# Graph attention in one pass: slots of a chunk sorted by node, and a segmented scan for the maxima

## The chip, the cores and the metric

The kernel runs on one core of a Trainium2 chip. The metric is the device time of one execution in microseconds. Five engines work side by side: TensorE (PE, with weight loads shown apart as PEld), VectorE (DVE), ScalarE (ACT), GpSimd (POOL) and SyncE (SP), which issues most plain DMAs.

## The reference

Two graph layers over N = 3125 nodes of 256 features and E = 50000 edges, each with a residual and a layer norm. The first layer is graph attention with 8 heads of 32. The second multiplies by 16 relation matrices each way. The change touches the first alone:

```python
h = (x @ W).reshape(n, HEADS, OUT_DIM)
a_src, a_dst = einsum(h, att_src), einsum(h, att_dst)
e = leaky_relu(a_src[src] + a_dst[dst], 0.2)      # an edge, or a node's loop to itself
m = segment_max(e, dst)
e = exp(e - m[dst])
out = segment_sum(h[src] * e, dst) / segment_sum(e, dst)
```

## The kernel before, in words

Nodes stand in 25 tiles of 128 rows. Two counting sorts (`positions`, `permute`) put the edges into 416 chunks of 128 slots, so that all edges of one chunk end in one node tile (`tile_of` holds the tile of each chunk, `lo1` the row in the tile of each slot). Slots within a chunk stand in no order. The sort by the other end (`spot1`, `load1`) goes out with 392 small indirect DMAs of POOL (`send`, L366) and is read back in the second layer (`order_in`).

The stages, in order of time:

1. **Set-up, sorts, x @ W.** The table `h_table` (264 words of h and a_src, and 12 words that hold a_src split into three bf16 parts) goes to DRAM.
2. **The pass for maxima**, one chunk after another: POOL gathers the 128 rows of a chunk from `h_table` (L362); PE turns the split a_src over (L594) and adds to it, by ten bf16 matmuls, a large negative number wherever a slot is not of a node (`values`); ACT makes the matrix of distances for that (`noh`, L421) and keeps the turned values (L431); DVE takes the maximum over the 128 slots for 128 nodes and 8 heads (`largest`, L915) and folds it into the table `M` at the chunk's tile (`keep`, L923). The number of the tile comes from a register that is loaded from memory four at a time (`loads`, L243, TENSOR_LOAD). SP stores the gathered rows to `fetched`.
3. **The attention pass**, four chunks (a group, G = 4) at a time: SP reads the rows back from `fetched`; DVE makes one-hot matrices slot by node (`onehot`), PE turns them (L630) and spreads each node's terms to its slots (`to_edges`, matmuls with `ADC`), DVE works out the logits in three small steps (`z_step`: L992, L742, L996), ACT takes exp (L449), DVE multiplies the rows by the weights (L1009), PE sums them by node in f32 (`sums`), and DVE adds the sum to the accumulator (`add_sum`, L981). An add lags the multiply by four chunks. POOL meanwhile does the 392 sends.
4. **The layer norm**, then the products with the first relation matrices (`job`), whose results ACT writes out to `y_table`. POOL's 416 gathers of these (`yring`, L362) wait until all are out.
5. **The second relation products** beside the chunks of the first direction, then the chunks of the second, then the last layer norm.

DVE, PE, ACT and POOL each follow their own program in written order. An instruction waits on semaphores for the others. In DVE's code `v(...)` makes the next instruction wait until this one has ended, by the semaphore `vs`. Helpers give many operations one line number: L739 is every tensor_scalar, L742 every scalar_tensor_tensor, L506 every matmul (L813, L816 and L548 in the changed kernel).

## Time and profile before

| what | value |
| --- | --- |
| median of 3 runs | 2858.61 us (2858.19 to 2859.31) |
| the profiled execution | 2857.43 us, its span 2855.6 us |
| busy share of the span | PE 86%, DVE 67%, POOL 56%, ACT 29% |
| mean granted clock of TensorE | 0.911 |
| set-up, sorts, x @ W | 0 to 320 us |
| pass for maxima | 322 to 888 us |
| attention pass | 900 to 1315 us |
| layer norm and first products | 1315 to 1725 us |
| second products with chunks | 1725 to 2260 us |
| second chunks, end | 2260 to 2856 us |

The busy shares are averages over stages that have different limits, so each stage has to be read for itself.

### The profile page before, as it was taken

The numbers are of one execution on the slowest core, as the hardware profiler recorded it, in microseconds if no ns is written. First come the engines' busy times: TensorE is split into PE (matmuls) and PEld (weight loads), VectorE is DVE, ScalarE is ACT, GpSimd is POOL, SyncE is SP. The second block draws the span as 40 slices with busy tenths as digits, with TensorE's granted clock in tenths as the row PEclk, the third lists the DMA queues.
The fourth block names the chain that finished last, engine by engine and source line by source line (L and its number), as shares of the span: only waits on it lengthen the run. The fifth ranks groups of instructions, "written<-read, shape, count | busy, mean of one in ns | idle before, by whom it ended". The sixth has DMA issues, their size and how long they took to land.

```text
span 2855.6 us, 50132 instructions
## 1 busy us (share of the span) xinstructions
PE 2457.7 (86%) x11184; PEld 1338.9 (47%) x11185; DVE 1906.8 (67%) x5572; ACT 822.1 (29%) x2227; POOL 1597.2 (56%) x1664
## 2 busy tenths in 40 slices
PE   5899799888887999996799999999999786778871
PEld 2433355555554555563344445555555443434330
DVE  6599799999998999997810003445454555555557
ACT  0399544444443333332233332222222100000000
POOL 2000377777677777777400006777777677777770
PEclk7899999999998999998899999999999778776675
DMA  1100477666665444444243335666666633333333
GB/s 60 50 0 0 158 226 227 214 209 208 210 210 118 143 143 143 144 143 130 90 151 147 149 149 181 207 205 202 204 203 204 146 102 105 105 105 105 104 103 61
DMA packets 182485, 411.48 MB, mean 144 GB/s; under 512 B 45842, under 2 KB 64644, under 8 KB 182404
## 3 DMA queue, kind: packets, MB, share of 16 engines
q1 hardware_dynamic: 109956, 242.35, 24.3%
q0 software_dynamic: 72448, 168.14, 23.7%
q8 instruction: 40, 0.66, 0.1%
q14 instruction: 41, 0.34, 0.0%
HBM read 239.56 MB, written 170.79 MB: 144 GB/s over the span
## 4 chain that ended last, share of the span: by engine, by line
PE 47%; issue 18%; DVE 14%; POOL 8%; DVEq 6%; DMA 5%; ACT 2%; ACTq 1%; POOLq 0%
PE PS L506 46%; POOL WR L362 7%; DMA WR<-y_table,rows_of 5%; DVEq L243 3%; DVE M L923 2%; DVE arena L915 2%; DVE X L742 1%; DVE arena L739 1%; DVE WR L1009 1%; DVE WR L739 1%; ACT arena L415 1%; DVEq L923 1%; DVE n L1043 1%; ACT arena L414 1%; PE PS L630 1%
## 5 line engine op out<-in xcount | busy, mean ns | idle before, releaser
L506 PE MATMUL PS<-WR,arena 128*128 128x512 f32 (+2 forms) x3216 | 1181.0, 493 | 50.1 <-ACT ACC L477 18.4
L362 POOL DMA_INDIRECT WR<-y_table,rows_of x832 | 790.0, 950 | 609.4 <-DMA y_table<-ACC 331.9
L506 PEld LDWEIGHTS PS<-WR,arena 128*128 128x128 f32 (+1 forms) x3216 | 494.3, 169 | 567.5 <-issue 300.1
L506 PE MATMUL PS<-WR 128*128 128x257 f32 (+2 forms) x1724 | 622.8, 474 | 146.8 <-DMA WR<-y_table,rows_of 98.6
L1100 DVE TENSOR_TENSOR ACC<-ACC,PS 128x257 f32 x816 | 345.9, 424 | 455.5 <-PE PS L506 437.6
L362 POOL DMA_INDIRECT WR<-h_table,idx x416 | 393.5, 946 | 456.8 <-DVEq L910 303.7
L506 PEld LDWEIGHTS PS<-WR 128*128 128x128 f32 (+2 forms) x1724 | 343.7, 220 | 473.8 <-DMA WR<-y_table,rows_of 322.1
L506 PE MATMUL PS<-arena 128*128 128x128 bf16 (+2 forms) x4260 | 470.7, 257 | 57.6 <-DVE arena L915 41.5
L915 DVE TENSOR_REDUCE arena<-PS 128x8 f32<-128x1024 f32 x416 | 505.8, 1220 | 11.8 <-PE PS L506 11.8
L366 POOL DMA_INDIRECT order_table<-load,spot x392 | 397.0, 1013 | 127.9 <-issue 127.9
L506 PEld LDWEIGHTS PS<-arena 128*128 128x128 bf16 (+1 forms) x4260 | 301.3, 101 | 209.5 <-issue 49.3
L739 DVE TENSOR_SCALAR WR<-spots,lo_of 128x128 f32<-128x128 f16 x832 | 254.1, 306 | 0.0
L477 ACT ACTIVATE WR<-PS 128x512 f32<-128x512 f32 x200 | 119.5, 597 | 404.7 <-PE PS L506 404.7
L431 ACT ACTIVATE arena<-PS 24x128 bf16<-24x128 bf16 x416 | 111.1, 267 | 330.2 <-PE PS L594 328.1
L465 ACT ACTIVATE stat<-stat 128x5 f32<-128x5 f32 x15 | 3.1, 210 | 665.2 <-DVEq L1053 665.2
L1083 DVE MEMSET WR<- 128x8 f32 x1 | 0.1, 65 | 285.3 <-ACT ACC L477 285.3
L981 DVE TENSOR_TENSOR ACC<-ACC,PS 128x264 f32 x416 | 176.0, 423 | 15.8 <-PE PS L506 12.4
L477 ACT ACTIVATE ACC<-PS 128x512 f32<-128x512 f32 x200 | 118.3, 598 | 218.2 <-PE PS L506 218.2
L1009 DVE TENSOR_TENSOR WR<-WR 128x256 f32<-128x256 f32 x416 | 174.5, 420 | 0.7 <-ACT WR L449 0.7
L421 ACT ACTIVATE arena<-spots,lo_of 128x128 bf16<-128x128 f16 x418 | 160.6, 384 | 6.7 <-DVEq L910 6.7
L739 DVE TENSOR_SCALAR WR<-iota,WR 128x416 f16<-128x416 f16 (+1 forms) x394 | 124.2, 315 | 1.6 <-PE PS L506 1.4
L506 PEld LDWEIGHTS PS<-ADC,arena 128*128 128x128 f32 x832 | 103.0, 194 | 41.6 <-issue 41.2
(167 smaller groups left out, 1497.5 us busy)
## 6 DMA issues: line engine op xcount, KB each, us to landing
fetched<-WR SPq DMA_DIRECT2D x104, 552.0 KB
WR<-fetched SPq DMA_DIRECT2D x104, 552.0 KB
y_table<-ACC SPq DMA_DIRECT2D x200, 256.0 KB, 2.0
y_table<-WR SPq DMA_DIRECT2D x200, 256.0 KB, 2.8
WR<-y_table,rows_of POOLq DMA_INDIRECT x832, 3.1
WR<-h_table,idx POOLq DMA_INDIRECT x416, 2.9
order_table<-load,spot POOLq DMA_INDIRECT x392
WR<-L_gnn_Wf SPq DMA_DIRECT2D x2, 2048.0 KB, 13.3
```

Source lines behind the costliest of these rows:

```text
L362: pool.indirect_dma_start(out=to, out_offset=None, in_=table, in_offset=bass.IndirectOffsetOnAxis(ap=column, axis=0)).then_inc(done, 16)
L366: pool.indirect_dma_start(out=order_table, out_offset=bass.IndirectOffsetOnAxis(ap=spot1[:, c:c + 1], axis=0), in_=load1[:, c:c + 1], in_o ...
L421: act.activation(noh[:, u % 4, :], spots[:, :], ACT.Abs, scale=-1.0, bias=lo1[:, ds(n, 1)]).then_inc(noh_ready, 1)
L431: act.activation(asT[0:3 * H, u % 2, :], PS[0:3 * H, 4 + u % 2, 0:P // 2].bitcast(bf16), ACT.Copy).then_inc(ast_ready, 1)
L477: act.activation(stage[d][:, j, :], PS[:, j % 4, :], ACT.Copy).then_inc(job_out, 1)
L506: return pe.matmul(*args, **kw)
L739: return dve.tensor_scalar(out, in_, s1, s2, op0, op1, **kw)
L915: dve.reduce_max(mx[:, u, :], PS[:, (u % 2) * 2:(u % 2) * 2 + 2, :].rearrange("p b (h e) -> p (b h) e", h=4), AX.X).then_inc(max_taken, 1)
L923: tt(m, m, mx[:, u, :], ALU.max).then_inc(vs, 1)
L981: tt(m, m, PS[:, 4 + u, 0:HW], ALU.add).then_inc(acc_taken, 1)
L1009: tt(to[:, 0:D].rearrange("p (h c) -> p h c", h=H), rows[:, 0:D].rearrange("p (h c) -> p h c", h=H), to[:, D:HW].rearrange("p (h o) -> p h ...
L1100: tt(m, m, PS[:, 4 + u, 0:Y], ALU.add).then_inc(y_taken, 1)
```

## The change

The pass for maxima is gone, and with it `values`, `noh`, the split a_src, the store to `fetched` and the read back. Each row is gathered once. The maximum is kept as a running one: 16 chunks make a block (26 blocks), and before a block is attended, its maxima are folded into `M`, and the shift of the softmax is made anew from `M`. A tile that runs over the border of two blocks has its accumulator multiplied by exp(old shift - new shift) (`rescale`).

The maxima of a block come from a segmented scan. For this the slots of every chunk are sorted by node, ties by slot. PE writes the key of each slot to all partitions (`keys`), ACT takes the sign of its distance to each slot's own key (`signs`), PE sums the signs to ranks (`counts`), DVE compares a row of numbers with the ranks, which is the order matrix (`places`), and PE multiplies the slots' payload by it (`ordering`). DVE decodes the sorted payload into rows, gather indices and keys (`decode_sorted`). This runs 15 groups ahead of the attention (LEAD). Per block, PE turns a_src of the 16 chunks over (`spread_block`), DVE scans along the slots and picks the last slot of each node (`largest`, eleven steps), PE brings these to the nodes (`best_of_nodes`), and DVE folds them into `M` (`keep`) and makes the shift (`shift`). DVE's pieces are written between the multiplies of the attention.

The ring of gathered rows holds two blocks. 80 of the 392 sends stay ahead of the gathers, and 312 follow them. An add now lags its multiply by two chunks. The loops of the passes are written out instead of being loops of the engines.

```diff
@@ SP
-            for g in range(T1 // G):
-                for u in range(G * (g % 4), G * (g % 4) + G):
-                    sp.wait_ge(gath_h[u], 16 * (g // 4 + 1))
-                sp.dma_start(fetched[g, :, :], four_rows(g % 4)).then_inc(kept[g % 4], 16)
...
@@ POOL
+            for c in range(BEFORE):
+                send(c)
+            pool.wait_ge(h_out, 16)
             for n in range(T1):
-                if n >= 4 * G and n % G == 0:
-                    pool.wait_ge(kept[n // G % 4], 16 * (n // (4 * G)))
-                    pool.wait_ge(turned, n - 4 * G + G + 8)
-                fetch(ring[:, n % (4 * G), :], h_table, idx1[:, n:n + 1], gath_h[n % (4 * G)])
+                b, u = n // BL, n % BL
+                if u == 0:
+                    pool.wait_ge(decoded, b + 1)
+                if b > 1 and u % G == 0:
+                    pool.wait_ge(hp_ready, 4 * G + n - 2 * BL + G)
+                fetch(ring[b % 2][:, u, :], h_table, idx1[:, n:n + 1], gath_h[G * (b % 2) + u // G])
+            for c in range(BEFORE, C0):
+                send(c)
@@ ACT
+            def source_terms(b):
+                for q in range(G):
+                    act.wait_ge(gath_h[G * (b % 2) + q], 64 * (b // 2 + 1))
...
+            for g in range(T1 // G):
+                b, q = g // G, g % G
+                if q == 3 and b + 1 < NB:
+                    act.wait_ge(fz_ready, b + 1)
+                    act.activation(fac[:, 1, :], fac[:, 0, :], ACT.Exp).then_inc(fac_ready, 1)
+                if g + LEAD < T1 // G:
+                    signs(g + LEAD)
+                if g + 2 < T1 // G:
+                    turned_onehots(g + 2)
+                if g + 1 < T1 // G:
+                    wide_onehots(g + 1)
+                    exps(g + 1)
+                if g + LEAD < T1 // G + 2:
+                    places(g + LEAD)
+                if q == 0 and b + 1 < NB:
+                    source_terms(b + 1)
@@ PE
+            def best_of_nodes(b):
+                pe.wait_ge(best_ready, b + 1)
+                pe.wait_ge(oh_ready, BL * b + BL)
+                for u in range(BL):
+                    last = mm(PS[:, 4, 25 * u:25 * u + 25], ohb[:, (BL * b + u) % (2 * BL), :], best[:, u, 0:25], start=True, stop=True)
...
+                for u in range(G):
+                    sums(g, u)
+                    if b + 1 < NB:
+                        if q == 0 and u == 3:
+                            spread_block(b + 1)
+                        if q == 1 and u == 0:
+                            turn_best(b + 1)
+                        if q == 2 and u == 0:
+                            best_of_nodes(b + 1)
@@ DVE
+            def keep(b):
+                dve.wait_ge(merged, b + 1)
+                tiles = None
+                for u in range(BL):
+                    if u % G == 0:
+                        tiles = loads(dve, mybir.EngineType.DVE, tile_of[0][0:1, BL * b + u:BL * b + u + G], NT - 1)
+                    if u > 1:
+                        dve.wait_ge(vs, S.now - 1)
+                    m = M[u % 2][:, ds(tiles[u % G], 1), :].rearrange("p a h -> p (a h)")
+                    noted(tt(m, m, cmv[:, u, :], ALU.max))
+                dve.wait_ge(vs, S.now)
+            def shift(b):
+                if b:
+                    dve.wait_ge(shifted, b)
+                v(tt(n0[:, :, :], M[0][:, :, :], M[1][:, :, :], ALU.max))
+                v(tt(n0[:, :, :], n0[:, :, :], a_dst, ALU.add))
+                stt(ADC[b % 2][:, :, H:2 * H], n0[:, :, :], 0.2, n0[:, :, :], ALU.mult, ALU.max).then_inc(shifted, 1)
...
+            def beside(b, q, u):
+                if q == 0 and u == 1 and b:
+                    rescale(b)
+                if b + 1 < NB:
+                    if q == 1 and u == 0:
+                        largest(b + 1, 0)
+                    if q == 1 and u == 2:
+                        largest(b + 1, 1)
+                    if q == 1 and u == 3:
+                        largest(b + 1, 2)
+                        largest(b + 1, 3)
+                        largest(b + 1, 4)
+                    if q == 2 and u == 0:
+                        largest(b + 1, 5)
+                        largest(b + 1, 6)
+                    if q == 2 and u == 2:
+                        largest(b + 1, 7)
+                    if q == 2 and u == 3:
+                        largest(b + 1, 8)
+                if q == 3 and b + 3 < NB:
+                    decode_sorted(b + 3, u)
+            def attend(g):
+                b, q = g // G, g % G
+                first = max(G * g - 2, 0)
+                tiles = loads(dve, mybir.EngineType.DVE, tile_of[0][0:1, first:G * g + 2], NT - 1)
+                dve.wait_ge(p_ready, g + 1)
+                for u in range(G):
+                    n = G * g + u
+                    if n > 1:
+                        add_sum(n - 2, tiles[n - 2 - first])
...
+                    if u and g + 1 < T1 // G:
+                        z_step(g + 1, u - 1)
+                    beside(b, q, u)
+                if q == 2 and b + 1 < NB:
+                    largest(b + 1, 9)
+                    largest(b + 1, 10)
+                    keep(b + 1)
+                    shift(b + 1)
+                if q == 3 and b + 3 < NB:
+                    decode_sorted(b + 3, 4)
+                if g + LEAD <= T1 // G:
+                    places(g + LEAD)
+                if g + 6 < T1 // G:
+                    for u in range(G):
+                        onehot(g + 6, u)
```

In what follows a block's four groups are called q0 to q3.

DVE, the seam between two groups. Before, the last small step of the logits is followed by four one-hots, the register load and the next group's first add and multiply:

```order
L739 TENSOR_SCALAR arena<-spots,lo_of 128x128
L739 ISA
L739 TENSOR_SCALAR arena<-spots,lo_of 128x128
L243 ISA
L243 TENSOR_LOAD maps
L977 REGISTER_ALU [waits p_ready]
L979 REGISTER_ALU [waits agg_done]
L981 ISA [waits acc_taken]
L981 TENSOR_TENSOR ACC<-ACC,PS 128x264
L1009 TENSOR_TENSOR WR<-WR 128x256
```

In the changed kernel, at the end of q2, the last three steps of `largest` and the first of the 16 updates of `M` (L1087) stand there (one register load ahead of each four updates):

```order
L1148 TENSOR_TENSOR arena<-arena,PS 128x32 [waits vs]
L1071 TENSOR_TENSOR arena<-arena,PS 128x128 [waits vs]
L1073 TENSOR_TENSOR arena<-arena,PS 128x128 [waits vs]
L1075 TENSOR_TENSOR arena<-arena 128x128 [waits vs]
L272 TENSOR_LOAD maps [waits merged]
L1087 ISA
L1087 TENSOR_TENSOR M<-M,arena 128x8
L1087 ISA
L1087 TENSOR_TENSOR M<-M,arena 128x8
L1087 ISA [waits vs]
L1087 TENSOR_TENSOR M<-M,arena 128x8
```

and after the sixteenth update the shift (L1094 to L816), the difference for `rescale` (L1103), the four order matrices (L813, arena to arena) and only then the one-hots and the next group's first add (L1134):

```order
L1094 TENSOR_TENSOR n<-M 128x200 [waits shifted,vs]
L1095 TENSOR_TENSOR n<-n,ACC 128x200 [waits vs]
L816 SCALAR_TENSOR_TENSOR ADC<-n 128x25x8 [waits vs]
L272 TENSOR_LOAD maps [waits fac_ready,shifted]
L1103 ISA
L1103 TENSOR_TENSOR fac<-ADC 128x8
L813 TENSOR_SCALAR arena<-arena 128x128 [waits ordered,collected]
L813 TENSOR_SCALAR arena<-arena 128x128 x3
L813 TENSOR_SCALAR arena<-spots,lo_of 128x128 [waits best_out,oh_wide,oht_ps] x4
L272 TENSOR_LOAD maps
L1134 ISA [waits acc_taken,agg_done,p_ready]
L1134 TENSOR_TENSOR ACC<-ACC,PS 128x264
```

So all of `keep` and `shift` now stands between the last multiply of q2 and the first of q3.

PE, one group in the attention pass. Before, the one-hots of a later group are turned and the four sums (128x264) follow:

```order
L630 MATMUL PS<-identb,arena 128x128 [waits oh_ready]
L630 MATMUL PS<-identb,arena 128x128 x3
L648 REGISTER_ALU [waits oh_wide]
L649 REGISTER_ALU [waits hp_ready]
L506 MATMUL PS<-WR,arena 128x264 [waits acc_taken]
L648 REGISTER_ALU
L649 REGISTER_ALU [waits hp_ready]
L506 MATMUL PS<-WR,arena 128x264 [waits acc_taken]
L648 REGISTER_ALU
```

In the changed kernel the four spreads of `to_edges` for the next group stand ahead of these (in q3 with a wait on the coming block's `shifted`), and between the turned one-hots and the sums stand `keys` (128x128), `counts` (128x1) and `ordering` (128x2), four each, and in q2, shown here, after the first sum the sixteen matmuls of `best_of_nodes` (128x25):

```order
L685 MATMUL PS<-identb,arena 128x128 [waits oht_ready,oh_ready]
L685 MATMUL PS<-identb,arena 128x128 x3
L548 MATMUL PS<-arena 128x128 [waits signed] x4
L548 MATMUL PS<-arena 128x1 [waits collected,signed] x4
L548 MATMUL PS<-idx,arena 128x2 [waits collected,sorting_ready]
L548 MATMUL PS<-idx,arena 128x2 x3
L548 MATMUL PS<-WR 128x264 [waits acc_taken,hp_ready,oh_wide]
L548 MATMUL PS<-arena 128x25 [waits oh_ready,best_ready]
L548 MATMUL PS<-arena 128x25 x15
L548 MATMUL PS<-WR 128x264 [waits acc_taken,hp_ready,oh_wide] x3
```

What moved: the sums of a group, which ran right behind the turned one-hots, now stand behind twelve small matmuls and what these wait for.

## Rows read from the trace of the kernel before

**Rows 1.** Windows: us; busy (x) of PE, PEld, DVE, ACT, POOL; granted clock; DMA.

```profile
322.00:888.00 566.00, 499.01 (x4576) 310.30 (x4576) 519.67 (x834) 232.35 (x832) 408.06 (x432) 0.99 0.71 217
900.00:1315.00 415.00, 392.94 (x2080) 247.58 (x2080) 393.77 (x1557) 140.99 (x313) 313.89 (x314) 0.98 0.47 137
2260.00:2800.00 540.00, 411.03 (x946) 209.22 (x946) 313.75 (x944) 0.00 (x0) 397.97 (x419) 0.72 0.39 103
```

**Rows 2.** Groups by line, VectorE, pass for maxima: busy, mean ns, idle before.

```profile
L915 DVE TENSOR_REDUCE arena<-PS 128x8 f32<-128x1024 f32 x416 | 505.8, 1220 | 11.8 <-PE PS L506 11.8
```

**Rows 3.** Timeline, VectorE, one group of the attention pass: start, duration, instruction.

```profile
1102.77 0.43 DVE L981 TENSOR_TENSOR ACC<-ACC,PS 128x264 f32 x1
...
1103.45 0.42 DVE L981 TENSOR_TENSOR ACC<-ACC,PS 128x264 f32 x1
...
1105.84 0.17 DVE L996 TENSOR_TENSOR arena<-arena,PS 128x32 f32<-128x32 f32 x1
1105.94 0.73 DVE L739 TENSOR_SCALAR arena<-spots,lo_of 128x128 bf16<-128x128 f16 x4
...
1106.60 0.43 DVE L981 TENSOR_TENSOR ACC<-ACC,PS 128x264 f32 x1
```

**Rows 4.** Timeline, PE: first the pass for maxima, then one attention group.

```profile
602.00 0.89 PEld L506 LDWEIGHTS PS<-arena 128*128 128x128 bf16 x10 [0.15 <-issue]
...
1102.95 1.06 PE L506 MATMUL PS<-ADC,arena 128*128 x8
...
1103.86 0.38 PE L630 MATMUL PS<-identb,arena 128*128 128x128 bf16 x4
...
1104.08 2.60 PE L506 MATMUL PS<-WR,arena 128*128 128x264 f32 x8
```

**Rows 5.** Register loads (min/median/max ns), then timeline of VectorE's table updates and 200-element steps.

```profile
L243 DVEq TENSOR_LOAD <-maps x417: 339/352/2117, 331.5 to 2794.2; - x139
...
603.50 0.17 DVE L923 TENSOR_TENSOR M<-M,arena 128x8 f32 x1 [0.40 <-DVE arena L915]
...
887.22 0.17 DVE L923 TENSOR_TENSOR M<-M,arena 128x8 f32 x1 [0.21 <-DVE M L923]
...
887.82 0.37 DVE L742 SCALAR_TENSOR_TENSOR ADC<-n 128x200 f32<-128x200 f32 x1
```

**Rows 6.** VectorE, steps of 128 elements in the set-up, and the scans there.

```profile
18.54 0.23 DVE L739 TENSOR_SCALAR WR<-iotaf 128x128 f32<-128x128 f32 x1
18.80 0.29 DVE L768 TENSOR_TENSOR spots<-iotaf,WR 128x128 f16<-128x128 f32 x1
...
L805 DVE TENSOR_TENSOR_SCAN WR<-arena,PS x2: 960/961/962, 34.9 to 75.3; 57x392 f32<-57x392 f32 x2
```

**Rows 7.** Groups by line, ScalarE, the two passes.

```profile
L421 ACT ACTIVATE arena<-spots,lo_of 128x128 bf16<-128x128 f16 x416 | 159.9, 384 | 0.0
```

**Rows 8.** Gathers' time to landing; POOL's gathers and sends in the timeline and by line.

```profile
WR<-h_table,idx POOLq DMA_INDIRECT x416, 2.9
...
322.90 0.95 POOL L362 DMA_INDIRECT WR<-h_table,idx  x1 [0.30 <-issue]
...
1724.83 0.99 POOL L362 DMA_INDIRECT WR<-y_table,rows_of  x1 [331.85 <-DMA y_table<-ACC]
...
L366 POOL DMA_INDIRECT order_table<-load,spot x392: 965/970/1935, 868.3 to 1391.9; - x196
```

**Rows 9.** Granted clock around a pause of PE, and five sums of the last chunks.

```profile
1405.00:1410.00 5.00, 1.90 (x3) 0.82 (x4) 4.19 (x18) 2.46 (x6) 0.00 (x0) 0.89 0.23 84
1410.00:1415.00 5.00, 5.00 (x10) 2.14 (x9) 4.74 (x12) 1.20 (x2) 0.00 (x0) 0.77 0.48 179
...
2426.08 6.17 PE L506 MATMUL PS<-WR 128*128 128x257 f32 x10 [0.51 <-DMA WR<-y_table,rows_of]
```

**Rows 10.** Timeline, VectorE: the first step after the sort, the first after the attention pass.

```profile
315.20 0.59 DVE L739 TENSOR_SCALAR WR<-PS 128x416 f32<-128x416 f32 x1 [1.97 <-PE PS L506]
...
1315.46 0.36 DVE L739 TENSOR_SCALAR n<-ACC 128x200 f32<-128x200 f32 x1
```

More of the change, by code:

```diff
@@ L33 @@
 RANK_BANKS = (4, 5, 2)
-ABSENT = -(2.0 ** 100)
+FAR = 2.0 ** 100
 LN_EPS = 1e-5
@@ new lines, in _, with signs @@
+            for k in range(NG):
+                rows = min(LR, T1 - k * LR)
+                act.activation(loT[0:rows, k, :], PS[0:rows, 0, 64 * k:64 * k + 64].bitcast(f16), ACT.Copy).then_inc(keys_kept, 1)
+            def signs(h):
+                for u in range(G):
+                    n = G * h + u
+                    act.wait_ge(keyed, G * h + G)
+                    if h:
+                        act.wait_ge(ranked_in, n - G + 1)
+                    act.activation(sg[:, u, :], PS[:, 2, u * P:(u + 1) * P], ACT.Sign, bias=kap[:, n:n + 1]).then_inc(signed, 1)
@@ new lines, in _ @@
+            act.wait_ge(keys_kept, NG)
+            for h in range(LEAD):
+                signs(h)
+                if h:
+                    places(h)
+            source_terms(0)
+            turned_onehots(0)
+            wide_onehots(0)
+            turned_onehots(1)
+            exps(0)
+            for g in range(T1 // G):
[14 more added lines that the diff above has]
+                    source_terms(b + 1)
@@ L608, in sixteen @@
-            def sixteen(i, last=False):
-                for u in range(4 * G):
-                    if u < 4 * G - 1:
-                        turn(i, u + 1)
-                    elif not last:
-                        turn(i + 1, 0)
-                    values(i, u)
-            turn(0, 0)
-            sixteen(0)
-            with pe.Fori(1, T1 // (4 * G) - 1) as i:
-                sixteen(i)
-            sixteen(T1 // (4 * G) - 1, last=True)
-            pe.wait_ge(shift_ready, 1)
-            pe.sem_inc(adc_done, G)
@@ L926, in maxima @@
-            def maxima(i, first=False):
-                for u in range(8):
-                    largest(8 * i + u, u)
-                    if first and u == 0:
-                        before = [None, *loads(dve, mybir.EngineType.DVE, tile_of[0][0:1, 0:G], NT - 1)[0:G - 1]]
-                    elif u % G == 0:
-                        before = loads(dve, mybir.EngineType.DVE, tile_of[0][0:1, ds(8 * i + u - 1, G)], NT - 1)
-                    if u or not first:
-                        keep(8 * i + u - 1, (u - 1) % 8, before[u % G])
@@ L938, in _ @@
-            maxima(0, first=True)
-            with dve.Fori(1, T1 // 8) as i:
-                S.loop(i - 1, 8)
-                maxima(i)
-            S.end(T1 // 8 - 1)
-            keep(T1 - 1, 7, loads(dve, mybir.EngineType.DVE, tile_of[0][0:1, T1 - G:T1], NT - 1)[G - 1])
-            dve.wait_ge(vs, S.now)
-            a_src, a_dst = Hn[:, :, D:HW], Hn[:, :, HW:XW]
-            v(tt(n0[:, :, :], M[:, :, :], a_dst, ALU.add))
-            v(stt(ADC[:, :, H:2 * H], n0[:, :, :], 0.2, n0[:, :, :], ALU.mult, ALU.max))
@@ L1019, in _ @@
-            for q in range(3):
-                for u in range(G):
-                    onehot(q, q, u)
-            for k in range(3):
-                if k:
-                    dve.wait_ge(vs, S.step())
-                z_step(0, 0, k)
-            for q in range(4):
-                attend(0, q, first=q == 0)
-            with dve.Fori(1, ROUNDS) as i:
-                S.loop(i - 1, 8)
-                for q in range(4):
-                    attend(i, q)
-            S.end(ROUNDS - 1)
-            for q in range(TAIL):
-                attend(ROUNDS, q, last=q == TAIL - 1, ahead=q < TAIL - 3)
@@ new lines, in _ @@
+            places(LEAD - 1)
+            for k in range(11):
+                largest(0, k)
+            keep(0)
+            shift(0)
+            for k in range(5):
+                decode_sorted(2, k)
+            for k in range(3):
+                z_step(0, k)
+            for g in range(T1 // G):
+                attend(g)
+            for u, tile in enumerate(loads(dve, mybir.EngineType.DVE, tile_of[0][0:1, T1 - 2:T1], NT - 1)):
+                add_sum(T1 - 2 + u, tile)
+            v(tt(n0[:, :, :], a_src, a_dst, ALU.add))
```

512 lines of the change are left out of this document (324 added, 188 removed).

## The prediction

> **What bounds the kernel now.** I read the windows by stage first, then the groups by line, then the timeline inside one group. The pass for maxima takes 566 us, with VectorE busy for 520 of it and the 16 DMA engines 71% busy; the attention pass takes 415 us, VectorE busy for 394, PE for 393 [rows 1]. In the first, one thing paces VectorE: 416 reductions of 1.22 us each, straight out of PSUM [rows 2]. In the second the timeline shows no gap: an add and a multiply come every 0.68 us, four one-hots take 0.66 us, and from one group's first add to the next it is 3.83 us [rows 3]. VectorE is the bound in both, PE is close behind in the second. From the first step after the sort to the first step after the attention pass is 1315.5 - 315.2 = 1000.3 us [rows 10]. That is the sum that the change replaces; from there on nothing in the program differs but POOL's sends.
>
> **What VectorE does per block of 16 chunks.** The attention work stays: 4 x 3.83 = 15.3 us [rows 3]. Added are:
> - order matrices: four comparisons of 128 elements per group, of the one-hots' kind, 0.66 us, so 2.6 us.
> - `largest`: a step of 128 elements takes 0.23 us (one input) or 0.29 us (two), and a step that waits for the one before starts 0.03 us after its end [rows 6]. Three casts and five two-input steps in a chain are 3 x 0.26 + 5 x 0.32 = 2.4 us. The scan is not shown at this size: 392 elements take 0.96 us, so 0.25 (by the plain steps) to 0.4 us, and I take 0.4. With its copy, its small step, and the first and eighth steps, 1.1 us more. Sum 3.9 us.
> - `keep`: sixteen updates of 8 elements. One that waits for the one before starts 0.21 us after its end [rows 5]; here each waits for the last but one, so a pace of (0.16 + 0.21) / 2 = 0.19 us, 3.0 us. Four register loads of 0.35 us stand between them, and after a load the update starts some 0.2 us later [rows 5]; no long instruction covers them. 4 x 0.57 = 2.3 us. Sum 5.3 us. (Below: 3 us, if the loads slip under the updates; above: 9 us, if each load lasts 1.3 us as it does behind a running reduction, of which the maximum of 2.1 us in the row tells.)
> - `shift`: three steps of 200 elements at a pace of 0.40 us, a load and a small step [rows 5]: 2.0 us. `rescale`: a load, a step of 256 and one of 8, both waited for: 1.3 us. `decode_sorted`: ten small steps in pairs between multiplies, 0.1 us each, and three at its end: 1.3 us.
>
> Sum: 15.3 + 2.6 + 3.9 + 5.3 + 2.0 + 1.3 + 1.3 = 31.7, call it 32 us. Before, one block cost 16 x (566 + 415) / 416 = 37.7 us in two passes.
>
> **The waits in a block.** PE's work per group at full clock: sums 2.6, spreads 1.06, turned one-hots 0.38 us, and twelve small matmuls bound by their weight loads, 0.09 us each in the row (ten in 0.89) [rows 4]: 1.2 us with what lies between. That is 5.2 us a group, and with the sixteen matmuls of 25 columns (1.6 us) and the turns 23.5 us a block: less than 32. But the add now lags by two chunks. From the last multiply of a group PE needs 0.65 + 1.06 + 0.38 + 1.2 + 0.65 and some 0.25 us on the way, 4.2 us, until the next group's first sum is there; VectorE wants it at that group's third add, after the order matrices, one-hots and two pairs, 2.8 us, and whatever stands beside. So:
> - q0: `rescale` and the end of `decode_sorted` cover it. No wait.
> - q1: it needs the scan of the next block, whose last four gathers POOL may only start when q3's last multiply is done. POOL issues one every 1.25 us and they land 2.9 us after issue [rows 8]: 3.9 + 2.9 = 6.8 us; ScalarE's copy and PE's turn make it 8.5 us. VectorE comes there at 8.3 us, but PE, held by this, starts its group late, and VectorE waits 1.9 us at the third add: 2.1 us in all.
> - q2: the sixteen matmuls stand between the sixth step of `largest` and the eighth: 0.5 us.
> - q3: PE waits for `shifted`, some 7 us idle behind `keep`. After a pause of a few us in the layer norm PE runs at a mean clock of 0.77 for the next 5 us though it never stops [rows 9]. With PE slow for its first 4 us the third add waits 1.2 us.
>
> That is 3.8 us, with roundings 3.5: **35.5 us per block**. ScalarE's part, four signs at 0.38 us [rows 7], two copies, exp and two small ones, is under 4 us a group and hidden under 6 to 7.
>
> **The sum.** Sort end to keys 4 us. Run-in: the ordering of 15 groups goes round PE and ScalarE at about 2.2 us a group (33 us; the first gathers start in the middle of it and are all there after 43 us), then block 0's scan, `keep` and shift with nothing beside: 62 us to the first multiply. Block 0: 31.4. Blocks 1 to 24: 24 x 35.5 = 852, less 9 where ordering and decoding run out. Block 25, with no successor: 17.5. Last adds 1. Then the nodes' own terms, 25 multiplies and 25 adds at 0.34 us (half a pair) and five small steps: 19.5. Sum 978.4 us for 1000.3: -21.9. In the set-up two large POOL fills fall away and VectorE gets 18 small steps: an estimated -1.5 (+-3). The profiled execution took 2857.4 us, 1.2 below the median, and its span 2855.6, so the sum is made against 2857.4: **2834 us**.
>
> **Sends.** Before, 392 sends ran from 868.3 to 1391.9 us, 1.34 us each, and then POOL sat idle for 332 us until the products were out [rows 8]; that idle time is the cover of the 312 that move behind the gathers. The gathers end near 1235 us by my count, the sends at 1235 + 312 x 1.34 = 1653, and the products at 1294 (the end of the sum) + 409 (1724.8 - 1315.5) = 1703 us [rows 8, 10]. They cost nothing up to 1.5 us each; single ones last up to 1.94 us [rows 8]. The 80 ahead run beside the sort, where POOL is idle.
>
> The fetched copy costs nothing now and gives nothing back: in the attention pass the DMA share is 0.47 and VectorE's steps are back to back [rows 1, 3].
>
> **Rivals.**
> - *PE's clock swings through the whole pass* (slower). In the last chunks PE gets one sum each 1.3 us, half of the time without work, and the mean clock there is 0.72, against 0.98 in the attention pass with 2.6 us of sums in 3.83 [rows 1, 3, 4]. In the new pass there are 2.6 us of sums in some 7, the rest being matmuls of 1 to 25 columns. At half clock a sum takes 1.23 us instead of 0.65 [rows 4, 9], PE's lead-in 4.3 instead of 2.7 us, and a block worked through the same way takes 47 us; slow for half of the time, 42 us. 25 x 6.5 us: about 2995 us. It decides, that is makes it slower than before, from a block of 36.5 us, PE slow for a tenth of the time beyond q3. Against it: the groups q0 to q2 leave PE no pause above 1.5 us.
> - *The chains cost more than their steps* (slower): loads that last longer, refills that land later than 2.9 us. 38.5 us a block, 25 x 3 more: 2909 us.
> - *The waits vanish* (faster): PE's sums overlap with what stands beside; 32.5 us a block: 2759 us.
> - *POOL's sends come last*: at 1.9 us each they would end 124 us after the products, 2958 us; only with all as slow as the slowest.
>
> The rule of the Trainium skill on the first rival ("TensorE: Matmul & The Clock Gate", section "HAM oscillation — how this bites in real kernels"): a PE that waits between short bursts is put back to half rate again and again. The clock of 0.72 in the last chunks agrees with it; the attention pass at 0.98 shows the other side.
>
> **How the numbers follow.** Forecast 0.45 (its own range 2790 to 2855), clock 0.20, dearer chains 0.18, no waits 0.14, sends or other 0.03. The range reaches from the no-waits case, less its uncertain scan and loads, to the clock case with PE slow for somewhat under half of the time: 2750 to 2980. Within 0.2% (5.7 us, about what a measurement of this kernel tells from nothing) lies a strip of the upper end of the forecast. Faster: 0.45 x 0.85 + 0.14 = 0.53; same 0.07; slower 0.40.
>
> **What would show it.** The pass should last from about 381 us to 1275, 35.5 us per sixteen chunks, with VectorE busy some 85%; the updates of `M` and the loads between them near 5.3 us; PE idle for some 7 us in each block just there, its clock low after it and near 1 otherwise; sends over some 50 us before the first gather of the second layer. I am wrong in the clock if its mean over the pass is under 0.85 and a sum's two instructions last 1.2 us in q0 to q2; wrong in the chains if `keep` takes over 7 us; wrong in the refill if VectorE does not wait for PE in q1.

## The result, and the profile of the changed kernel

The changed kernel takes **2792.1 us** (median of 4 runs, 2791.0 to 2792.9) against 2858.4 us (2855.4 to 2859.3): a ratio of **0.977, 95% interval 0.9753 to 0.9786**, so 66 us faster. The forecast was 24 us faster, 2834 us. The profiled execution has a span of 2790.1 us.

The ends of the new pass first, in VectorE's timeline (start, duration, instruction): the first step after the sort, the first multiply, and the first step after the pass.

```profile
313.03 0.59 DVE L813 TENSOR_SCALAR WR<-PS 128x416 f32<-128x416 f32 x1 [1.97 <-PE PS L548]
...
375.72 0.76 DVE L1185 TENSOR_TENSOR WR<-WR 128x256 f32<-128x256 f32 x2 [0.41 <-ACT WR L472]
...
1251.48 0.36 DVE L813 TENSOR_SCALAR n<-ACC 128x200 f32<-128x200 f32 x1
```

Where the old program needs 1315.5 - 315.2 = 1000.3 us [rows 10], the new one needs 1251.5 - 313.0 = 938.4. That is 61.9 of the 66 us; the set-up gives 2.2 and what follows the pass 1.5.

Windows of the changed kernel: the whole pass, then its even part (columns as in [rows 1]).

```profile
373.00:1242.00 869.00, 648.54 (x3652) 458.84 (x3651) 688.98 (x3109) 256.34 (x899) 413.20 (x434) 0.64 0.25 62
400.00:1200.00 800.00, 608.52 (x3439) 432.65 (x3440) 636.53 (x2905) 240.64 (x854) 365.35 (x384) 0.63 0.25 64
```

VectorE is busy for 80% of the even part, PE for 76%. PE's mean granted clock over the pass is 0.64, where the old attention pass had 0.98 and the old pass for maxima 0.99 [rows 1]. How long one block takes is read from the small step L1103 that each block has once, here by the sequencer's part of it, first and last start:

```profile
L1103 DVEq FUSED_REGOPS  x25: 86/86/94, 400.2 to 1208.7; - x25
```

24 intervals in 808.5 us: **33.7 us per block**, forecast 35.5. One block in windows: its q3, q0, q1, q2 up to the last multiply, and then `keep` and `shift`, which belong to q2.

```profile
802.75:809.40 6.65, 6.26 (x31) 4.46 (x31) 5.76 (x31) 2.71 (x10) 0.41 (x1) 0.50 0.00 1
809.40:815.60 6.20, 6.01 (x32) 4.62 (x31) 5.07 (x22) 2.15 (x6) 3.38 (x4) 0.50 0.31 87
815.60:823.80 8.20, 7.71 (x39) 5.57 (x38) 6.23 (x27) 3.12 (x13) 4.42 (x5) 0.61 0.25 67
823.80:829.50 5.70, 4.44 (x47) 3.05 (x46) 5.51 (x24) 2.15 (x6) 3.30 (x4) 0.94 0.37 93
829.50:836.50 7.00, 1.65 (x4) 0.94 (x5) 4.62 (x25) 0.36 (x3) 3.78 (x4) 0.50 0.31 82
```

In this block PE runs at half clock (a granted clock of 0.5) behind its pause in q2, through q3 and q0 and into q1, and is back at full clock in q2 alone. Over 24 blocks, with a group taken from its seam's one-hots to the next one's, the mean clock is 0.51 in q3, 0.55 in q0 and 0.73 in q1. The condition of the clock rival has come true, and yet the block is shorter than forecast. What VectorE waits for in 400 to 1200 us, which are 23.75 blocks (us in total, times, longest):

```profile
DVE ACC L1134 <- issue: 45.9, 91, 0.9
DVE ACC L1134 <- PE PS L548: 27.1, 55, 1.3
...
DVE ACC L1134 <- DVE ACC L1113: 10.9, 22, 0.6
DVE arena L813 <- ACT arena L445: 9.4, 22, 0.4
```

L1134 is the add of a sum. The first row is no wait for another engine: at nearly every seam between two groups VectorE stands still for 0.5 us ahead of the first add though all that the add reads is there. The seam of q3 to q0, VectorE, the one-hots and the first add:

```profile
810.10 0.74 DVE L813 TENSOR_SCALAR arena<-spots,lo_of 128x128 bf16<-128x128 f16 x4
811.33 0.43 DVE L1134 TENSOR_TENSOR ACC<-ACC,PS 128x264 f32 x1 [0.50 <-issue]
```

In that half microsecond the register load of the four tiles' numbers comes to its end. The load ahead of the add of q3 (started at 803.4 us) and one in `keep` (830.5 us), each as min/median/max in ns:

```profile
L272 DVEq TENSOR_LOAD <-maps x1: 971/971/971, 803.4 to 803.4; - x1
...
L272 DVEq TENSOR_LOAD <-maps x1: 357/357/357, 830.5 to 830.5; - x1
```

Both bring four words from the same tensor. The one in `keep` starts at an index that is a multiple of four, the one in the seam at `G * g - 2`, two short of one. The kernel before has the same two kinds. Its loads in the pass for maxima have an index one short of a multiple of four and last about 1.0 us, those in the attention pass are at multiples of four and last 0.34 us:

```profile
L243 DVEq TENSOR_LOAD <-maps x101: 961/1005/2117, 342.9 to 876.8; - x101
...
L243 DVEq TENSOR_LOAD <-maps x100: 339/344/353, 906.9 to 1299.1; - x100
```

The row of all together hid this behind a median of 352 ns [rows 5].

`keep` itself, VectorE: sixteen updates in fours, with a load ahead of each four:

```profile
830.21 0.29 DVE L1075 TENSOR_TENSOR arena<-arena 128x128 f32<-128x128 f32 x1
831.03 0.70 DVE L1087 TENSOR_TENSOR M<-M,arena 128x8 f32 x4 [0.53 <-DVE arena L1075]
832.10 0.62 DVE L1087 TENSOR_TENSOR M<-M,arena 128x8 f32 x4 [0.37 <-DVE M L1087]
...
834.71 0.37 DVE L1094 TENSOR_TENSOR n<-M 128x200 f32<-128x200 f32 x1
```

From the end of L1075 (830.50) to 834.71 it is 4.2 us, forecast 5.3. And PE's lead-in, which is the spreads of each node's terms, the turned one-hots, eight of the small matmuls and the last four. First q3 at half clock, then the ends of the same in q2 at full clock:

```profile
802.31 1.89 PE L548 MATMUL PS<-ADC,WR 128*128 x8 [5.47 <-issue]
804.03 0.59 PE L685 MATMUL PS<-identb,arena 128*128 128x128 bf16 x4
804.41 0.72 PE L548 MATMUL PS<-arena 97*128 97x128 f16 x8
805.00 0.24 PE L548 MATMUL PS<-idx,arena 128*128 128x2 f16 x4
805.50 4.54 PE L548 MATMUL PS<-WR 128*128 128x264 f32 x8 [0.26 <-issue]
...
823.93 1.06 PE L548 MATMUL PS<-ADC,WR 128*128 x8
...
825.39 0.24 PE L548 MATMUL PS<-idx,arena 128*128 128x2 f16 x4
```

That is 2.9 us at half clock, where 4.3 was forecast, and 1.7 at full clock, where 2.7 was. A sum, which is two matmuls, takes 4.54 / 4 = 1.1 us here, against 0.65 at full clock [rows 4].

POOL: all sends (80 ahead of the gathers, 312 behind them), then the first gather of the second layer.

```profile
L368 POOL DMA_INDIRECT order_table<-load,spot x392: 954/959/2241, 129.2 to 1593.6; - x196
...
1660.27 0.97 POOL L364 DMA_INDIRECT WR<-y_table,rows_of  x1 [65.71 <-DMA y_table<-ACC]
```

The sends are done 66 us before the products are, some 50 were forecast.

### The profile page after: what moved, and what is told of

It reads as the page before. It is cut to its first block, busy times and chain, and to the rows that moved or that the text cites. A ratio compares the mean times of both kernels' runs of the same rounds, so it can differ in the third digit from the quotient of the medians.

```text
span 2790.1 us, 41101 instructions
## 1 busy us (share of the span) xinstructions
PE 2226.3 (80%) x8381; PEld 1254.6 (45%) x8381; DVE 1715.8 (61%) x6436; ACT 725.5 (26%) x2073; POOL 1624.6 (58%) x1658
## 4 chain that ended last, share of the span: by engine, by line
PE 35%; POOL 6%; DVE 5%; DMA 5%; issue 3%; DVEq 1%; ACT 0%; POOLq 0%; ACTq 0%
PE PS L548 34%; POOL WR L364 6%; DMA WR<-y_table,rows_of 5%; DVE X L816 1%; DVE n L1244 1%; DVE X L813 0%; DVE ACC L813 0%; DVE ACC L1237 0%; ACT ACC L519 0%; DVE ACC L1275 0%; DVE ACC L1277 0%; DVE ACC L1276 0%; DVE ACC L1301 0%; DVEq L272 0%; DVE X L1348 0%
## 5 line engine op out<-in xcount | busy, mean ns | idle before, releaser
L548 PE MATMUL PS<-WR 128*128 128x257 f32 (+3 forms) x2556 | 1011.9, 512 | 221.5 <-DMA WR<-y_table,rows_of 107.1
L548 PE MATMUL PS<-WR,arena 128*128 128x512 f32 (+1 forms) x2384 | 908.4, 516 | 31.6 <-ACT ACC L519 18.5
L548 PEld LDWEIGHTS PS<-WR 128*128 128x128 f32 (+2 forms) x2556 | 531.7, 237 | 676.2 <-DMA WR<-y_table,rows_of 315.5
L548 PEld LDWEIGHTS PS<-WR,arena 128*128 128x128 f32 (+1 forms) x2384 | 362.3, 161 | 443.8 <-issue 286.0
L364 POOL DMA_INDIRECT WR<-h_table,idx x208 | 197.7, 950 | 291.5 <-DVE WR L1185 173.1
L364 POOL DMA_INDIRECT arena<-h_table,idx x208 | 198.2, 953 | 225.5 <-DVE WR L1185 175.3
L548 PE MATMUL PS<-ADC,WR 128*128 x832 | 160.7, 331 | 144.4 <-issue 100.8
L813 DVE TENSOR_SCALAR WR<-spots,lo_of 128x128 f32<-128x128 f16 x832 | 256.8, 309 | 0.1
L548 PEld LDWEIGHTS PS<-ADC,WR 128*128 128x128 f32 x832 | 158.4, 279 | 177.6 <-issue 173.7
L1134 DVE TENSOR_TENSOR ACC<-ACC,PS 128x264 f32 x416 | 176.8, 425 | 93.0 <-issue 46.9
L548 PE MATMUL PS<-arena 97*128 97x128 f16 (+4 forms) x1400 | 133.4, 237 | 12.5 <-ACT arena L432 9.7
L548 PEld LDWEIGHTS PS<-arena 97*128 97x128 f16 (+3 forms) x1400 | 119.2, 131 | 33.0 <-ACT arena L432 10.9
L813 DVE TENSOR_SCALAR WR<-iota,WR 128x416 f16<-128x416 f16 (+1 forms) x394 | 125.1, 318 | 1.4 <-PE PS L548 1.2
```

The lines of the kernel that those rows point to most:

```text
L364: pool.indirect_dma_start(out=to, out_offset=None, in_=table, in_offset=bass.IndirectOffsetOnAxis(ap=column, axis=0)).then_inc(done, 16)
L548: return pe.matmul(*args, **kw)
L813: return dve.tensor_scalar(out, in_, s1, s2, op0, op1, **kw)
L1134: tt(m, m, PS[:, 5 + n % 3, 0:HW], ALU.add).then_inc(acc_taken, 1)
```

## The experiments

The block was explained in three ways, of which the third came up behind the first four runs. **A**: VectorE's own work sets the pace, and PE's low clock is covered. **B**: PE's half clock sets it. **C**: VectorE's queue sets the seams: the load of 0.97 us, whose index is off a multiple of four, is not hidden by the instructions ahead of it.

The first four kernels ran beside runs of the kernel before at 2855.1 us, the next four at 2859.1, the last four at 2858.7; ratios are against these.

**The load early in the seam.** It is issued ahead of the order matrices instead of behind the one-hots:

```
+                if g + 1 < T1 // G:
+                    ahead[0] = loads(dve, ..., tile_of[0][0:1, G * g + 2:G * g + 6], NT - 1)
                 if g + LEAD <= T1 // G:
                     places(g + LEAD)
```

> One change to the changed kernel: the register load of the next group's four tile numbers is issued ahead of the order matrices and one-hots instead of behind them. In the changed kernel VectorE stands some 0.5 us before the first add of a group, 45.9 us in 91 places, put down to issue. Theory A (VectorE's own program sets the pace, PE's low clock is covered): the pause goes, 0.35 to 0.5 us in each of 104 groups, 36 to 46 us less, 2746 to 2756 us. Theory B (PE at half clock sets the pace of the groups, VectorE only meets it at another place): the pause comes back as waits for PE, 0 to 12 us less, 2780 to 2792 us.

Measured: 2807.3 us, ratio 0.9823 (0.9807 to 0.984), 15 us **slower** than the changed kernel. The stop moved with the load and grew:

```profile
DVE arena L813 <- issue: 65.6, 72, 1.3
```

Behind the one-hots the load has their 0.74 us to hide in; here nothing long stands ahead of it. Neither A nor B had expected more time. The stop belongs to the load and goes where the load goes.

**PE filled in its pause.** 44 matmuls of 256 columns, results thrown away, in q2 where PE waits for `shifted`:

```
+                if q == 2 and b + 1 < NB:
+                    pe.wait_ge(signed, min(G * (g + LEAD + 1), T1))
+                    for _ in range(44):
+                        mm(PS[:, 2, 0:256], ident16, iota16[:, 0:256], start=True, stop=True)
```

> One change to the changed kernel: 44 matmuls of 256 columns that nobody reads are put on PE behind the last sum of q2, where it stands idle for some 5.2 us per block; at full clock they take about 4.8 us. Theory A: the granted clock of the pass rises from 0.64, but the time moves by less than 0.4% (under 11 us), since VectorE's waits for PE are only 27 us in 24 blocks. Theory B: with the clock at 0.9 or more the block loses 2 us or more, 50 us less in all, 2740 us. If the fillers last longer than the hole, the next spreads come late and the time rises by at most 2 us a block.

Measured: 2791.1 us, ratio 0.9768 (0.9752 to 0.9785): no change. The mean clock did change, over 400 to 1180 us, here the changed kernel, then this one with its waits and PE in one q3:

```profile
400.00:1180.00 780.00, 593.14 (x3363) 421.61 (x3364) 623.55 (x2855) 236.53 (x845) 349.93 (x369) 0.62 0.26 65
```
```profile
400.00:1180.00 780.00, 671.30 (x4386) 489.59 (x4383) 624.98 (x2862) 236.57 (x845) 351.29 (x370) 0.75 0.26 65
...
DVE ACC L1138 <- issue: 44.7, 90, 0.9
...
DVE ACC L1138 <- PE PS L548: 23.4, 40, 1.7
...
804.84 1.06 PE L548 MATMUL PS<-ADC,WR 128*128 x8 [1.21 <-issue]
...
808.03 4.54 PE L548 MATMUL PS<-WR 128*128 128x264 f32 x8 [1.49 <-issue]
```

The fill's own matmuls are part of the mean of 0.75. What it did for the rest is narrower: the lead-in of q3 runs at full clock, its sums in the block shown still at half clock, and over 24 blocks the mean clock of q3 rises from 0.51 to 0.71 while that of q0 (0.55 and 0.53) and of q1 (0.73 and 0.73) stays. VectorE's stops are as before. So in the changed kernel a higher clock in q3 gives nothing. For q0 and q1 this run does not test B; there the waits for PE, 1.1 us a block in all, bound what a higher clock could give as long as the stops stand.

**One order matrix of four.** Three of the four comparisons of a group are left out, so the slots of these chunks come in another order and the sums are of other edges; the amount of the rest is the same.

```
-                for u in range(G):
-                    ts(sorting[:, u, :], iota2, ranks[:, u:u + 1], ALU.is_equal).then_inc(sorting_ready, 1)
+                ts(sorting[:, 0, :], iota2, ranks[:, 0:1], ALU.is_equal).then_inc(sorting_ready, 4)
```

> Left out: three of the four order comparisons of a group; the one matrix made orders all four chunks, so that slots stand in another order than by node. PE's and ScalarE's work is as before. Three comparisons of 0.165 us in 104 groups are 51 us of VectorE. Theory A: 40 to 51 us less, 2741 to 2752 us. Theory B: under 20 us less. The prediction's own term for this (0.66 us a group) is tested with it.

Measured: 2787.2 us, ratio 0.9758 (0.9742 to 0.9775). VectorE does 0.49 us less per group, 51 us in all, and the time falls by 5, with overlapping intervals. What was taken out came back as stops of the same kind:

```profile
DVE ACC L1133 <- issue: 78.2, 96, 1.0
```

A alone is wrong: in the seam the work of VectorE is not what ends last.

**All sends behind the gathers** (`BEFORE` = 0 instead of 80).

> One change to the changed kernel: all 392 sends follow the gathers, none stands ahead. In the changed kernel the 312 end at about 1595 us and the second layer's first gather starts at 1660 us, so 65 us are spare. 80 more at 1.30 us are 104 us: the gathers of the second layer start 39 us late, and if nothing else gives way the time rises by 39 us to about 2831 us. If the cover were larger than read (the gathers not bound to the end of the products), no change.

Measured: 2834.0 us, ratio 0.9916 (0.99 to 0.9933), 42 us more. POOL's last send is issued at 1702.1 us and the first gather of the second layer 1.3 us behind it, 43 us later than in the changed kernel:

```profile
L368 POOL DMA_INDIRECT order_table<-load,spot x392: 965/969/2260, 1185.8 to 1702.1; - x196
...
1703.42 0.99 POOL L364 DMA_INDIRECT WR<-y_table,rows_of  x1 [0.30 <-issue]
```

The rival of the sends would have decided without the 80 that go ahead: they are worth 42 us.

**Loads on multiples of four.** The seam loads its own group's four numbers and keeps the last two of the group before in registers:

```
-                tiles = loads(dve, mybir.EngineType.DVE, tile_of[0][0:1, first:G * g + 2], NT - 1)
+                own = loads(dve, mybir.EngineType.DVE, tile_of[0][0:1, G * g:G * g + G], NT - 1)
+                tiles = [*(held[0][2:4] if g else []), *own[0:2]]
+                held[0] = own
```

> One change to the changed kernel: the four tile numbers of a group are loaded from an index that is a multiple of four (the group's own), and the two of the group before are kept in registers, instead of one load from an index two off. The same count of loads at the same place. In the traces so far such a load lasts 0.97 us at every seam of the changed kernel and at least 0.96 us in 101 loads of the old maxima pass (index one off), but 0.35 us in 100 loads of the old attention pass and in keep (multiples of four). Theory C (the seam is bound by VectorE's queue: ScalarE's copy, eight dispatches, then a 0.97 us load because its four words are off a multiple of four): the load takes 0.35 us, the 0.50 us before the first add go, 40 to 50 us less, 2742 to 2752 us. Rival D (the load lasts 0.97 us because it stands behind one-hots that wait for semaphores): it stays at 0.97 us and the time at 2792 us.

Measured: **2771.6 us**, ratio 0.9696 (0.9674 to 0.9718), 20.5 us below the changed kernel. The load is short now and the first add stands right behind the one-hots; loads in 400 to 1200 us, the seam of q0 to q1, and the waits of 400 to 1180 us:

```profile
L272 DVEq TENSOR_LOAD <-maps x246: 317/341/356, 400.9 to 1198.1; - x123
...
803.89 0.73 DVE L813 TENSOR_SCALAR arena<-spots,lo_of 128x128 bf16<-128x128 f16 x4
804.68 0.43 DVE L1134 TENSOR_TENSOR ACC<-ACC,PS 128x264 f32 x1
...
809.06 0.43 DVE L1134 TENSOR_TENSOR ACC<-ACC,PS 128x264 f32 x1 [1.98 <-PE PS L548]
...
DVE ACC L1134 <- PE PS L548: 49.4, 56, 2.0
...
DVE ACC L1134 <- issue: 11.3, 21, 1.2
```

Nothing but the index and two kept registers differ, and the load stands where it stood, so C is shown and the rival D is refuted: the load went from 0.97 to 0.34 us and 33 of 45 us of stops went with it. Of the 11 us left in that row 8 stand ahead of the third add of q0, which is no seam. Twice the gain of 20 us was expected; the waits for PE doubled instead, to 49 us, of which 36 are ahead of the third add of q1, one of them the 2 us shown.

**The same, with one order matrix of four** (left out as above).

> The run before with three of four order comparisons left out (slots stand in another order than by node). Alone, leaving them out gave 5 us of the 51 that their 0.165 us each would be. Theory C: with the load short, VectorE itself is the bound at the seam, and the comparisons count: 25 to 50 us below the run with loads on multiples of four. Theory B (PE's half clock paces the groups): under 10 us below it.

Measured: 2759.7 us, ratio 0.9662 (0.964 to 0.9685), 12 below the last, with intervals that just overlap, where 51 us of work are gone. Both forecasts missed, the 25 to 50 us of C and the under 10 of B.

**Shorter seams.** Loads on multiples of four as above, and besides the one-hots and the load stand ahead of the order matrices, four one-hots share one wait, and `keep` issues its loads one step ahead.

> The changed kernel with loads on multiples of four, and further: the one-hots and the next group's load stand ahead of the order matrices, only the first of four one-hots waits for semaphores, and in keep the next four tile numbers are loaded ahead of the four updates that run. Theory C: beyond the run with loads on multiples of four, three times 0.35 us less per block in keep (26 us) and up to 0.4 us a group where VectorE waits for ScalarE's copies (9 us seen): 20 to 40 us more, about 2715 us, the best of all. Theory B: no more than 10 us below that run, with waits for PE up by what is saved.

Measured: 2773.9 us, ratio 0.9705 (0.9685 to 0.9725), no better than loads on fours alone. Waits for PE rose to 58 us and the loads of `keep` were not hidden: its three pauses of 0.35 to 0.37 us became two, but the one ahead of the first update grew from 0.52 to 0.90. Neither new order gained anything; the forecast of 20 to 40 us missed.

**The kernel before, its loads on multiples of four.** The pass for maxima loads eight words from a multiple of four and uses four of them:

```
-                        before = loads(dve, ..., tile_of[0][0:1, ds(8 * i + u - 1, G)], NT - 1)
+                        before = loads(dve, ..., tile_of[0][0:1, ds(8 * i + u - G, 2 * G)], NT - 1)[G - 1:2 * G - 1]
```

> The kernel before with one change: in its pass for maxima eight tile numbers are loaded from an index that is a multiple of four, of which four are used, instead of four from an index one off. There VectorE stood 29.6 us in 72 places before the first update of M. Theory C: the loads fall from 0.97 us and more to some 0.4 us, hidden behind the reduction of 1.22 us, and up to 30 us go: 2826 to 2840 us. Rival D: no change, 2855 us. Also a bound on how much of the old time was this.

Measured: 2831.9 us, ratio 0.9903 (0.9887 to 0.992): 27 us faster than the kernel before. VectorE's longest-standing stop in that pass, first in the kernel before and then here:

```profile
DVE M L923 <- DVE arena L915: 29.6, 72, 0.9
```
```profile
DVE M L923 <- DVE arena L915: 0.5, 1, 0.5
```

The loads themselves, eight words each, now take 0.6 us behind the same reductions:

```profile
L243 DVEq TENSOR_LOAD <-maps x101: 594/598/895, 343.9 to 844.1; - x101
```

So 27 of the 1000.3 us that the changed kernel replaced were this cost too.

**Loads on fours and PE filled.** B is tried again where waits for PE are what is left.

> Seam loads on multiples of four as in the kernel of 2771.6 us, and 44 matmuls of 256 columns in PE's pause of q2 besides. Their results are thrown away. In the changed kernel such matmuls raised the clock and changed no time. Now VectorE waits for PE in the seams (51 us between 400 and 1180 us, up to 2.0 us at a time), and PE's matmuls of q3 run at half clock after the pause (lead-in 2.9 us, sums 1.1 us each). Theory B (once the register load is short, PE's half clock sets the end of a group): q3 begins 1.2 us earlier, 24 times, and q0 perhaps as well: 2730 to 2750 us. Theory A (the clock is covered even here): 2771 (+-4), with the waits for PE turned into something else.

Measured: 2749.5 us, ratio 0.9605 (0.9588 to 0.9623), 22 us below loads on fours alone; 32.0 us per block instead of 32.7. q3 now starts at full clock, 0.84 us behind the fill:

```profile
812.13 4.97 PE L548 MATMUL PS<-iota,arena 128*128 128x256 f16 x44
817.94 1.06 PE L548 MATMUL PS<-ADC,WR 128*128 x8 [0.84 <-issue]
```

The edit that gave nothing above gives 22 us here: with the load short, B holds for q3. Its mean clock over 24 blocks rises from 0.53 to 0.75, while q0 has 0.78 and 0.73 and q1 0.65 and 0.70. The waits for PE fall from 49 to 36 us.

**The same on the shorter seams.**

> The kernel with the shortest seams (one-hots and load ahead of the order matrices, 2773.9 us) and the same 44 matmuls in q2. There VectorE waited for PE for 60 us. Theory B: as the last one or better, 2725 to 2750 us, since less of VectorE's own work stands in the seam. Theory A: 2774 (+-4).

Measured: 2754.6 us, ratio 0.963 (0.9613 to 0.9646). The fill gives 19 us here, and the shorter seams still nothing.

**28 matmuls instead of 44.**

> As the first of this set with 28 such matmuls instead of 44, so 3.0 us of them at full clock instead of 4.7 us: PE is free again 1.5 to 3 us before q3's logits can start. If the clock needs PE at work up to the end of the pause, q3 starts at half clock and the time is 2765 to 2772; if it is enough that the pause is broken, the time is that of 44.

Measured: 2768.9 us, ratio 0.9684 (0.9668 to 0.97), which the interval does not tell from no fill. PE is idle for 1.9 to 2.9 us between fill and q3. Behind that the spreads of q3 run at either clock, here in 1.77 us in one block and in 1.06 us in another:

```profile
660.75 1.06 PE L548 MATMUL PS<-ADC,WR 128*128 x8 [2.57 <-issue]
...
823.51 1.77 PE L548 MATMUL PS<-ADC,WR 128*128 x8 [2.57 <-issue]
```

They take 1.06 to 1.14 us in 18 of 25 blocks, so it is not the clock at which q3 begins that is lost. It is the clock of q3 as a whole: 0.57 in the mean of 24 blocks, against 0.75 with 44 matmuls and 0.53 without a fill. So the 22 us go with the clock of q3, and not with the presence of the extra matmuls.

**44, and ten more at the head of q3's sums.**

> As the first of this set, and ten more such matmuls at the head of q3's sums, where PE waits 1.5 us for the first product. Theory B: the fall of the clock in the middle of q3 is put off, q0 runs at full clock too, and a block loses another 1 to 2 us: 2700 to 2735 us. If the ten delay the first sum (1.1 us at full clock, 2.1 at half), it is 10 to 25 us slower than the first.

Measured: **2744.2 us**, ratio 0.9594 (0.9574 to 0.9615), 31.7 us per block. The intervals of this and the kernel with 44 alone overlap, so the ten are not shown to help, and they do no harm; both forecasts, 2700 to 2735 us and 10 to 25 us more, missed. The clock did what was forecast, with a mean of 0.97 in q3 and 0.85 in q0, and yet this brought no more than the 5 us that the intervals do not tell from nothing. What is left is in q1. There VectorE's third add waits for PE, PE for ScalarE's copy of the next block's terms (L453), and that for the last gathers, ScalarE, PE and VectorE in one block:

```profile
825.26 0.31 ACT L453 ACTIVATE arena<-arena 128x128 f32<-128x128 f32 x1 [1.23 <-DMA arena<-h_table,idx]
825.63 0.33 PE L664 MATMUL PS<-identf,arena 128*128 128x128 f32 x1 [1.30 <-ACT arena L453]
828.74 0.43 DVE L1142 TENSOR_TENSOR ACC<-ACC,PS 128x264 f32 x1 [1.01 <-PE PS L548]
```

This copy waits for gathers in all 24 blocks here, 22 us in all, and in 4 of 24 in the changed kernel, 5 us. Of the 40 us that VectorE waits for PE here, 32 are ahead of this add. With loads on fours and fill, this is the fastest of all, 48 us below the changed kernel and 114 below the kernel before.

## Why the prediction was right or wrong, step by step

**The direction and the trade were right.** The pass for maxima, 566 us, was traded for block maxima, order matrices and decoding that cost VectorE some 15 us a block, and the block is still paced by VectorE, its register loads included. The clock of PE and the make-up of the waits were not as forecast. The time lies in the range, but the gain is 66 us where 24 were forecast.

**The step that failed is the block term, 35.5 us; it measured 33.7.** Over 24 blocks that is 43 us, and 42 were missed in all. What stands beside nearly cancels: the run-in took 62.7 us from the sort's end to the first multiply where 66 were forecast (-3), block 0 and the end of the pass together 7 more than forecast, the tail 19.2 for 19.5, set-up and rest 2 less.

Inside the block, the work was put too high, not the waits. Waits were forecast at 3.5 us. Measured, per block: 45.9 / 23.75 = 1.9 us of stops in the seams, 27.1 / 23.75 = 1.1 for PE, 9.4 / 23.75 = 0.4 for ScalarE's copy, together 3.5. That leaves 33.7 - 3.5 = 30.2 us of work for the 32 forecast. `keep` makes 1.1 of the difference: the pace of an update was 0.16 us, not 0.19, and a load cost a pause of 0.35 us, not 0.57 (0.53 the first). `shift` took 1.8 us for 2.0, `rescale` 1.1 for 1.3, `largest` 3.6 for 3.9. The 1.1 us of `rescale` hold the 10.9 / 23.75 = 0.5 us that the profile puts down to its last step (L1113); that wait is 1.8 us in all in the last kernel, where PE is faster in q0, so some of it may be a wait for PE.

**The sum of the waits was right by luck.** The waits for PE were forecast at 3.5 us a block and are 1.1: in the block at 802 to 836 us the third add waits 0.7 us in q1 where 1.9 were forecast, and 0.3 in q3 where 1.2 were. One term of that working was too high. PE's lead-in at full clock, 2.7 us, adds up the durations of rows that overlap, as their starts in [rows 4] show, and takes the twelve small matmuls at 1.2 us; it measured 1.7 us, the small ones 0.6 of it. In place of these waits stand 1.9 us of stops in the seams that the prediction did not have at all. Of the register loads it took the median, 0.35 us, and explained the maximum in the row by a running reduction [rows 5]. Behind the same reductions the loads from a multiple of four take 0.6 us, 0.9 at most, so the reduction does not explain the 1.0 us. Split by pass, the same row would have shown 101 of its 417 loads, all in the pass for maxima, at about 1.0 us. The order listing of the diff had the load right behind the one-hots in both kernels; only the index differs.

**The clock rival: its condition came true, its price did not.** The mean clock is 0.64, under the 0.85 at which the prediction would be "wrong in the clock", and half-clock sums last 1.1 to 1.2 us where 1.2 was named; from q3 to q1 PE is slow, not for the 4 us that the forecast gave it. By the rival's own terms a block had to take 42 us or more, and it takes 33.7. Its price was off because the lead-in takes 2.9 us at half clock instead of 4.3, and because PE's slack took up the rest: where the fill raised the clock of q3 to 0.71, the time did not move. Its reading of the last chunks, "half of the time without work", fits a PE at full clock; in the row PE is busy for 411 of 540 us [rows 1].

The rule of the Trainium skill cited there ("TensorE: Matmul & The Clock Gate", section "HAM oscillation — how this bites in real kernels") agrees with the trace on what the clock does: behind each pause of 5 to 6 us in q2 the spreads of q3 take 1.9 us instead of 1.06. Undoing part of the fall in q3 gained nothing in the changed kernel, and 22 us once the seams were short.

**The other rivals.** Dearer chains: `keep` stayed under 7 us, but one condition named there, loads that last longer, came true in the seams, at 1.9 us a block. Vanished waits: in part, as those for PE fell to 1.1 us and the stops stood in their place. Sends last: with 80 ahead there are 66 us of slack, without them it is 42 us dearer. In "what would show it", `keep` near 5.3 us (4.2), a PE pause of some 7 us (5.1 to 6.1) and VectorE busy 85% (80%) were too high, and the clock "near 1 otherwise" was wrong.

**What stays open.** The waits for PE that are left in the filled kernels lie mostly in q1, behind the last gathers, as the prediction had reasoned for that group (1.9 us forecast, 32 / 24 = 1.3 us in the last kernel). No run changed when these gathers start, so that this is their cause is read from the trace and not shown by an experiment. How much of `keep`'s 4.2 us could be hidden was not settled; nor why an index off a multiple of four makes the load slow, only that it does.

## What to carry to other kernels

A row that groups all instances of a small instruction hides two kinds of it: when its maximum is far from its median, split it by stage before its median goes into a sum. In the changed kernel a fix of the second limit (the clock) measured as nothing until the first (the load) was gone, and the fix of the first came back in large part as waits for PE; such pairs are tried together as well as alone. A low clock is a price only where the engine's slack ends before the other's work does.

## What the runs showed of the hardware

- A register load of four words on VectorE takes 0.32 to 0.36 us from an index that is a multiple of four. It takes 0.97 us from an index two short of it, and 1.0 us in the median (0.96 at least, 2.1 at most) from an index one short of it. Eight words from a multiple of four take 0.6 us.
- Four matmuls of 128 columns and four of 1 column together take 0.72 us at half clock, and four of 2 columns 0.24 us.
- Behind an idle time of 0.84 us the spreads of q3 ran at full clock (1.06 us). Behind 2.57 us they ran at full clock in some blocks and at half in others (1.06 and 1.77 us), in kernels that differ in 16 matmuls of fill.
